# Spreading four of the seven operand loads at a change of segment over the steps after it

### Which function is being tuned?

```python
x = x + attention(layernorm(x))              # x: 4 x 2048 x 4096, head width 1024
h = silu(layernorm(x) @ Wg.T) * (layernorm(x) @ Wu.T)   # Wg, Wu: 11008 x 4096, dequantized
x = x + h @ Wd.T                             # Wd: 4096 x 11008, dequantized
# dequant: (q - zero) * scale, one zero and one scale for each group of 128 inputs
```

### Which lines change?

In segments 0, 1 and 2 (`m < 48`), operands 0 to 3 of the next segment are now asked for at the steps 2, 4, 6 and 8 of the segment. Before, segment 0 alone did this (operands 7 to 10); operands 14 to 17 were asked for at the steps 15 and 16, and 21 to 24 at the steps 31 and 32, among the loads of the three operands that the step after the change needs at once.

```diff
                 if m % 16 == 15 and m < 48:
                     load_operand(x + 1)
                     load_operand(x + 2)
-                if m in (16, 32):
-                    load_operand(x - 1)
                 hold_d(m, "a4", chain_d(m), 1, 3)
-                if m in (15, 31):
-                    load_operand(x + 3)
-                    load_operand(x + 4)
                 if m + 1 < ND:
                     hold_d(m + 1, "a0", chain_d(m + 1), 1, 0)
                 if m % 16 == 14 and m < 48:
                     load_operand(x)
-                if m in (2, 4, 6, 8):
-                    load_operand(6 + m // 2)
+                if m % 16 in (2, 4, 6, 8) and m < 48:
+                    load_operand(x - 5 + m % 16 // 2)
                 hold_d(m, "a5", chain_d(m), 0, 1)
-                if m in (15, 31):
-                    load_operand(x + 5)
```

### What did one profiled run look like?

One profiled execution on the slowest core, in us unless ns is written; L12 is line 12 of the kernel. 1 busy time (PEld: TensorE's weight loads), 2 busy tenths in 40 slices (PEclk: granted clock), 3 DMA queues, 4 the chain that ended last, 5 costly groups with the idle time before them and its releaser, 6 DMA issues.

```text
span 4380.1 us, 54180 instructions; the slowest of 8 cores (4348.9 to 4380.1 us)
## 1 busy us (share of the span) xinstructions
PE 4194.1 (96%) x19168; PEld 1868.3 (43%) x19168; DVE 2722.8 (62%) x3209; ACT 591.4 (14%) x1014; POOL 288.1 (7%) x389
## 2 busy tenths in 40 slices
PE   6999999985999999999999999999989989899999
PEld 1444444431444444444444444444434434444444
DVE  6142001458777776777777777777756757566776
ACT  0000102341111111111111111111111111111111
POOL 0000000110000000000000000000001101001000
PEclk7999999997999999999999999999999999999999
DMA  7734445484445455454554545554478787877876
GB/s 126 125 60 71 76 75 85 127 264 135 128 135 137 127 147 143 128 141 128 142 146 129 144 128 140 140 137 135 135 199 207 180 212 166 215 170 168 222 193 144
DMA packets 147895, 636.25 MB, mean 145 GB/s; under 512 B 16656, under 2 KB 22960, under 8 KB 113840
## 3 DMA queue, kind: packets, MB, share of 16 engines
q0 software_dynamic: 56624, 240.18, 29.3%
q1 hardware_dynamic: 86976, 353.15, 26.5%
q10 hardware_dynamic: 4032, 39.45, 2.9%
HBM read 526.81 MB, written 173.02 MB: 160 GB/s over the span
## 4 chain that ended last, share of the span: by engine, by line
PE 87%; DMA 7%; DVE 4%; issue 2%; ACT 1%; DVEq 0%; POOL 0%; ACTq 0%; SPq 0%; POOLq 0%
PE bank L1272 47%; PE bank L1369 20%; PE bank L1107 8%; PE bank L1130 5%; DMA dstg<-dq 3%; PE bank L1278 2%; DMA rr<-y 1%; PE bank L1168 1%; PE bank L1205 1%; DMA xo<-xin 1%; DMA op<-op_scr 1%; PE bank L1248 1%; PE bank L1093 1%; DMA x<-xin 1%; PE bank L1376 1%
## 5 line engine op out<-in xcount | busy, mean ns | idle before, releaser
L1272 PE MATMUL bank<-t,wsl 128*128 128x512 bf16 x5504 | 1247.1, 380 | 7.7 <-DVE t L601 4.8
L1369 PE MATMUL bank<-op,dsl 128*128 128x512 bf16 x4816 | 1066.7, 382 | 56.7 <-DVE out L789 39.1
L1272 PE MATMUL bank<-b,wsl 128*128 128x512 bf16 x4128 | 921.0, 380 | 0.9 <-ACT s L976 0.9
L1272 PEld LDWEIGHTS bank<-t,wsl 128*128 128x128 bf16 x5504 | 539.0, 98 | 660.0 <-issue 13.0
L1369 PEld LDWEIGHTS bank<-op,dsl 128*128 128x128 bf16 x4816 | 473.1, 98 | 639.0 <-issue 82.8
L1272 PEld LDWEIGHTS bank<-b,wsl 128*128 128x128 bf16 x4128 | 404.3, 98 | 489.5 <-issue 3.7
L443 DVE SCALAR_TENSOR_TENSOR wsl<-stg,sz 128x2048 bf16<-128x2048 uint16 x258 | 582.2, 2284 | 0.5 <-PE bank L1278 0.5
L1107 PE MATMUL bank<-x,w_bf 128*128 128x512 bf16 x1536 | 359.3, 390 | 21.7 <-DVE x L401 16.6
L491 DVE TENSOR_TENSOR wsl<-wsl,wsl 128x2048 bf16<-128x2048 bf16 x86 | 105.4, 1225 | 369.3 <-PE bank L1278 369.3
L661 DVE SCALAR_TENSOR_TENSOR dsl<-dstg,ds 128x1408 bf16<-128x1408 uint16 (+2 forms) x240 | 297.1, 1271 | 25.1 <-DMA dstg<-dq 18.0
L1034 ACT ACTIVATE out<-bank 128x512 f32<-128x512 f32 x256 | 152.4, 597 | 989.7 <-PE bank L1369 908.4
(11 more groups left out here) (142 smaller groups left out, 2874.7 us busy)
## 6 DMA issues: line engine op xcount, KB each, us to landing
stg<-guq SPq DMA_DIRECT2D x172, 1024.0 KB, 8.2
dstg<-dq SPq DMA_DIRECT2D x96, 704.0 KB, 6.0
y<-out POOLq DMA_DIRECT2D x128, 512.0 KB, 5.8
op_scr<-hao POOLq DMA_DIRECT2D x43, 1024.0 KB, 8.9
hs_scr<-hao POOLq DMA_DIRECT2D x84, 512.0 KB, 7.5
w_bf<-wqkv POOLq DMA_DIRECT2D x40, 1024.0 KB, 10.3
op<-op_scr ACTq DMA_DIRECT2D x21, 1408.0 KB, 17.3
sz<-gusz SPq DMA_DIRECT2D x86, 256.0 KB, 4.4
```

The costliest lines, as they stand in the source:

```text
L1272: last = e.matmul(out=bank[:], lhsT=wslot(m, u)[:, j * 128:(j + 1) * 128], rhs=b[:, j * 512:(j + 1) * 512], start=(start and j == 0), stop ...
L1369: last = e.matmul(out=bank[:], lhsT=dslot(m, u)[:, j * 128:(j + 1) * 128], rhs=b[:, j * 512:(j + 1) * 512], start=(start and j == 0), stop ...
```

### What were the times without the change?

| | before |
|---|---|
| median of 3 timed runs | 4486.86 us |
| lowest, highest timed run | 4369.81, 4877.44 us |
| the profiled execution, its own time | 4381.83 us |
| its span, slowest core (7) | 4380.1 us |
| spans of the 8 cores | 4348.9 to 4380.1 us |
| PE busy in the span | 4194.1 us (96%) |
| VectorE busy | 2722.8 us (62%) |
| matmuls of the down stage (L1369) | 4816, from 3226.3 to 4370.8 us |
| TensorE's idle time ahead of them, ended by VectorE's `out` (L789) | 39.1 us, 8 times |
| the same, ended by the operand loads | 10.6 us, 4 times |

### What did the forecast say?

TensorE was taken to bound the down stage, except at changes of segment, where DMA bandwidth does. A gain of 25 us, from 4381.8 us profiled and 4369.8 us fastest timed, gave 4350 us, range 4325 to 4390 us.

### Faster or slower?

The kernel now needs 0.74% less time.

| | before | after |
|---|---|---|
| lowest timed run | 4369.81 us | 4334.0 us |
| the profiled execution, its own time | 4381.83 us | 4336.68 us |
| its span, slowest core | 4380.1 us (core 7) | 4334.8 us (core 2) |
| the down stage's matmuls, first to last start, mean of 8 cores | 1133.4 us | 1103.7 us |
| TensorE's idle time ended by VectorE's `out`, mean of 8 cores | 35.3 us | 15.1 us |

The ratio of the times is 0.9926, with a 95% interval of 0.9906 to 0.9945: the kernel is faster by 0.7%, about 32 us. The medians (4486.86 us before, 4338.94 us after) don't give this ratio, since they also count executions in which half of the chip ran at a lower granted clock; the ratio leaves those out.

What follows compares the result with a forecast made beforehand.

Steps and rivals of the forecast that it cites:

- What bounds the kernel at the change, and what the change frees: At the first two changes of segment: operand loads share DMA with weights; missing matmuls cost 15.6 and 22.9 us.
- Moved loads cost nothing: Moved loads land as in the first segment, at DMA share 0.82 with 140 matmuls per 30 us, costing nothing.
- The feared backlog: From the third step of a change of segment, each of eight moved loads delays weights; about 4400 us, no own chance.
- The size: 25 us taken: At the first two changes of segment: gain taken as 25 us, between 19 us and 38 us.
- two bounds: First two changes of segment: gain 19 us if each still loses 9.6 us like the third, 38 us if nothing.

### Why was the prediction right in its direction and too small in its size?

**The main cause.** The down stage runs in four segments of 16 steps, and each segment needs its own seven operands. At two changes of segment of the kernel before, four operand loads that nobody needs for another 16 steps shared the DMA engines with the weights of the next step. A 704 KB weight load stayed on the critical chain for 28.4 us, VectorE could not dequantize, and TensorE stood. With these loads cut to a tenth of their bytes, but asked for at the same steps as before, the down stage took 1105.1 us in the mean of the cores, against 1133.4 us before and 1103.7 us with the change. That one run shows that it is the bytes, and not the asking.

**What bounds the kernel at the change, and what the change frees.** The prediction read this from the missing matmuls (67 of 140 in a slice) and from VectorE's 9 us wait for weights. It held: at the first change the chain of waits names the weight loads for 17.3 and 28.4 us before, and at neither of the two changes does it name them after; TensorE's idle time ended by VectorE's `out` fell from 35.3 to 15.1 us in the mean of the cores. The wait is shorter and not gone: behind the three urgent operand loads that stay, a weight load still took 17.9 us, and VectorE waited 4.5 us for it.

**Moved loads cost nothing.** The prediction took this from segment 0, which had such loads at the same steps already, with a DMA share of 0.82 and no matmul missing. It held: inside segment 1 the share rose from 0.65 to the same 0.82, in segment 2 to 0.94, and the steps 19 to 31 took 221.5 us (221.6 before), the steps 35 to 47 197.7 us, as before. It holds for loads asked for one every second step, no more than that: with the four asked for at once in the middle of the segment, each burst cost 6 to 9 us, and the kernel kept only half of the stage's gain (15.6 of 29.7 us; ratio to the kernel before 0.9977, against 0.9926 with the change). The feared backlog, with the moved loads starting before a change of segment was worked off, did not come: the slice behind the first change is full already.

**The size: 25 us taken.** This is the step that missed. The prediction put 25 us between two bounds: 19 us if the two changes of segment fell to the 9.6 us that the third one lost, and 38 us if they lost nothing. They fell to 3.8 and 6.0 us, far below the third. In the mean of six cores the two changes gave 14.2 and 16.1 us, 30.3 us together in place of 25, and the stage became shorter by 29.7 us in the mean of all eight. The time fell by about 32 us (ratio 0.9926, interval 0.9906 to 0.9945), so 4350 us was expected and 4334.0 to 4338.94 us came.

The bounds were also read from too few slices. The slice ahead of the one used lacks another 9 matmuls at the third change, which lost 11.6 us and not 9.6 us, and the first change lost 17.6 us in three slices and not 15.6 us. With these the bounds are 17 and 40 us, and the 30.3 us measured still lie well above the lower one, which is the third change's.

The third change was a poor measure for the other two: it has the same three urgent operand loads, but it loses 12.6 us where they lose 3.8 and 6.0. With its extra scale and zero-point loads narrowed or moved it still lost 9.8 us and the stage became shorter by only 3.2 us, so these loads are not the main reason. That VectorE has more to do in each step there (23.7 us of work in a slice of 30 us in the mean of the full slices, where it has 20.7 us in segment 1), and catches up more slowly, is likely and was not tried; the cause stays open.

**A comparison that is easy to get wrong.** 4350 us looks like 3% under the median before, 4486.86 us. It was a forecast of 0.4 to 0.7%, from the fastest timed run, 4369.8 us, and the profiled execution, 4381.8 us, and the measured 0.7% is of that kind. Part of the difference between the two profiled executions lies ahead of the change: in the mean of the cores the down stage began at 3211.0 us, against 3219.0 us, 8 us of the 37.7 us by which the spans differ in the mean. With the four loads at once in mid-segment the stage began at 3217.0 us, with the third change's loads narrowed at 3216.1 us, though these kernels differ from the changed one only further on, so some 5 of the 8 us are not the change's doing. What makes the start vary is open.

### What carries over to other kernels?

Loads that are wanted long after should not be asked for where others are wanted at once, even on another queue and behind them: look for the stretches in which the DMA share reaches 1.0 and count the matmuls that are missing there and in the slice behind. Spread them over steps whose DMA share has room, one at a time; bursts of four in quiet places gave half of the stage's gain back. When one place is to serve as the measure for another, count all that differs between the two, the load of the engine that has to catch up too.

### What did the runs show of the hardware that was not expected?

A DMA share near 1 is no sign of harm by itself. In segment 2 of the changed kernel a slice had a share of 0.94 at 213 GB/s with all of its 141 matmuls, while with four loads asked for at once in mid-segment, at 0.97 and 261 GB/s, a 704 KB weight load took 19 us, where those of the changed kernel in segment 1 took 4.5 to 6.9 us.

What TensorE loses also goes beyond the wait. At the second change of the kernel before, the slices with 81 and 92 matmuls have 18.75 and 22.23 us of busy time at a granted clock of 0.83 in the mean, which lies between its two levels of 1.2 and 2.4 GHz. At the full rate of 140 in 30 us they would take 17.4 and 19.7 us, so the lower clock cost 1.4 and 2.5 us on top. With the change the slice behind the second change has a granted clock of 1.00 and all of its matmuls.
